# First attention: tokens split between the units, next keys at the pair's end, column terms four columns together

## The diff under test

The tokens of the next pair are split in five parts at units 7, 9, 11, 13 and 15, where before three parts stood at units 15, 16 and 17. The next pair's keys are made at the end of a pair: group 0 two units after the last, groups 1 and 2 ahead of the projection; the first pair's follow its queries. The column terms of a step are written four columns together, so that the copy reads them in order and writes runs of four.

```diff
--- before.py
+++ after.py
@@ -182,8 +182,8 @@
         a_q, a_k, a_v, a_qraw, a_ka, a_kb, a_ve, a_kae, a_rel, a_qa = (
             sem(n) for n in ("a_q", "a_k", "a_v", "a_qraw", "a_ka", "a_kb", "a_ve", "a_kae", "a_rel", "a_qa"))
-        a_qw, a_qb, a_xw = (
-            sem(n) for n in ("a_qw", "a_qb", "a_xw"))
+        a_qw, a_qb, a_xw, a_hi = (
+            sem(n) for n in ("a_qw", "a_qb", "a_xw", "a_hi"))
         a_s, a_nm, a_p, a_t, a_pta, a_o, a_own, a_on = (
             sem(n) for n in ("a_s", "a_nm", "a_p", "a_t", "a_pta", "a_o", "a_own", "a_on"))
@@ -265,12 +265,14 @@
         def position_terms(copy, cols, q):
-            got = ps[:, REL_BANKS[cols][q], 0:384].rearrange("p (k a x) -> p a k x", k=4, a=2 * G)
+            got = ps[:, REL_BANKS[cols][q], 0:384]
+            got = got.rearrange("p (a y k) -> p a y k", k=4, a=2 * G) if cols else \
+                got.rearrange("p (k a x) -> p a k x", k=4, a=2 * G)
             for r in range(HG):
                 rows = slice(64 * (r % 2) + 32 * cols, 64 * (r % 2) + 32 * cols + 32)
                 to = qs[rows, r // 2 * 2 * G:(r // 2 + 1) * 2 * G].rearrange("p a (y x) -> p a y x", x=W)
-                to = to.rearrange("p a y x -> p a x y") if cols else to
-                last = copy(to[:, :, 4 * q:4 * q + 4, :], got[32 * r:32 * r + 32])
+                to = to[:, :, :, 4 * q:4 * q + 4] if cols else to[:, :, 4 * q:4 * q + 4, :]
+                last = copy(to, got[32 * r:32 * r + 32])
             return last
         block = ctx.enter_context(nc.Block())
@@ -540,6 +542,33 @@
             V.tensor_copy(identb[:], ident[:]).then_inc(setup_dve, 1)
+            def tokens_split(it, nxt, part):
+                if part == 0:
+                    dve.wait_ge(a_v, 3 * it + 4)
+                    dve.wait_ge(ln_xt, 2 * it + 3)
+                    V.tensor_copy(xs[:, 0, 0:N], xt[:, 0, 0:N]).then_inc(a_hi, 1)
+                if part == 1:
+                    dve.wait_ge(a_hi, 2 * it + 1)
+                    V.tensor_tensor(xs[:, 1, 0:N], xt[:, 0, 0:N], xs[:, 0, 0:N].bitcast(F32), ALU.subtract)
+                if part == 2:
+                    dve.wait_ge(ln_xt, 2 * it + 4)
+                    V.tensor_copy(xs[:, 2, 0:N], xt[:, 1, 0:N]).then_inc(ln_hi, 1)
+                if part == 3:
+                    dve.wait_ge(ln_hi, it + 2)
+                    last = V.tensor_tensor(xs[R1:P, 2, 0:N], xt[R1:P, 1, 0:N], xs[R1:P, 2, 0:N].bitcast(F32), ALU.subtract)
+                    if not nxt:
+                        last.then_inc(ln_split, 1)
+                if part == 4 and nxt:
+                    dve.wait_ge(ln_xt_e, it + 2)
+                    V.tensor_copy(xs[:, 0, N:N + P], xt[:, 0, N:])
+                    V.tensor_copy(xs[:, 2, N:N + P], xt[:, 1, N:]).then_inc(a_hi, 1)
+                    dve.wait_ge(a_hi, 2 * it + 2)
+                    V.tensor_tensor(xs[:, 1, N:N + P], xt[:, 0, N:], xs[:, 0, N:N + P].bitcast(F32), ALU.subtract)
+                    V.tensor_tensor(xs[R1:P, 2, N:N + P], xt[R1:P, 1, N:], xs[R1:P, 2, N:N + P].bitcast(F32), ALU.subtract)\
+                        .then_inc(ln_split, 1)
             def body_a(it, nxt):
@@ -623,8 +652,8 @@
                         front_scale(*front, range(0, 3), [(ln_tr_e, it + 1)])
                     if u == 3:
                         front_scale(*front, range(3, front[2]))
-                    if 15 <= u < 18:
-                        front_split(it + 1, front[2], (a_v, 3 * it + 4), parts=(u - 15,))
+                    if u in (7, 9, 11, 13, 15):
+                        tokens_split(it, nxt, u // 2 - 3)
                 residual(it, (6, 7), o_proj, it, o_res)
             loop(dve, body_a)
@@ -1103,9 +1132,11 @@
                 product(ps[:, g, :], (CQ + g * P, CQ + g * P + P), xcols(0, N)).then_inc(a_q, 1)
+            def keys_of(g):
+                product(ps[:, 3 + g, :], (CK + g * P, CK + g * P + P), xcols(0, N)).then_inc(a_k, 1)
             def body_a(it, nxt):
-                for g in range(G):
-                    product(ps[:, 3 + g, :], (CK + g * P, CK + g * P + P), xcols(0, N)).then_inc(a_k, 1)
                 pe.wait_ge(o_res, 1 + it * 2)
@@ -1124,7 +1155,10 @@
                         at = 4 * step + k
                         for cols in range(2):
                             rows = q4.rearrange("p a (y x) -> p a y x", x=W)
-                            last = mm(ps[:, REL_BANKS[cols][step], 96 * k:96 * k + 96], relt[:, W * cols + at, :],
+                            to = ps[:, REL_BANKS[cols][step], 0:384]
+                            to = to.rearrange("p (a y k) -> p k a y", k=4, a=2 * G)[:, k] if cols else \
+                                to[:, 96 * k:96 * k + 96]
+                            last = mm(to, relt[:, W * cols + at, :],
                                       rows[:, :, :, at] if cols else rows[:, :, at, :], start=True, stop=True)
                     last.then_inc(a_rel, 1)
@@ -1174,6 +1208,10 @@
                         if u == UNITS:
                             pe.wait_ge(ln_split, it + 2)
                         queries(u - UNITS)
+                    if nxt and u == UNITS + 2:
+                        pe.wait_ge(a_p, base + UNITS)
+                        keys_of(0)
                     if u >= 4:
                         d, n = (u - 4) // 2, (u - 4) % 2
                         if n == 0:
@@ -1199,6 +1237,11 @@
                             pe.wait_ge(a_on, 1 + it * OUTS + u // 2 - 2)
                         front_turn_part(it + 1, u // 4 - 1, (ln_xt_e, it + 1))
+                if nxt:
+                    pe.wait_ge(a_pta, 1 + base + UNITS)
+                    for g in (1, 2):
+                        keys_of(g)
                 pe.wait_ge(a_on, 1 + it * OUTS + OUTS)
                 project(0, (6, 7))
@@ -1215,6 +1258,8 @@
             pe.wait_ge(ln_split, 1)
             for g in range(G):
                 queries(g)
+            for g in range(G):
+                keys_of(g)
             pe.wait_ge(setup_pool, 3)
             pe.wait_ge(setup_dve, 3)
```

## The program it belongs to

```python
B, H, W, DIM = (8, 16, 16, 192); NH = 12; HD = 16; WS = 14; N = WS * WS
h = layernorm(x, n1_w, n1_b)
win, pad_hw = window_partition(h, WS)          # 14 x 14 windows, borders padded
qkv = win.reshape(bw, N, DIM) @ qkv_w + qkv_b
...
attn = jnp.einsum('bqc,bkc->bqk', q * scale, k)
Rh = rel_pos_h[coords]; Rw = rel_pos_w[coords]
rel_h = jnp.einsum('bhwc,hkc->bhwk', r_q, Rh)
rel_w = jnp.einsum('bhwc,wkc->bhwk', r_q, Rw)
attn = attn + rel_h[:, :, :, :, None] + rel_w[:, :, :, None, :]
attn = softmax(attn); out = attn @ v; out = out @ proj_w + proj_b
x = shortcut + out
```

## Baseline

| | before |
|---|---|
| median of 3 runs | 961.5 us (959.38 to 962.42) |
| the profiled execution | 958.58 us, span 956.9 us |
| granted TensorE clock, mean | 0.97 of full speed |
| TensorE matmul busy | 872.8 us, 91% |
| VectorE busy | 473.1 us, 49% |
| ScalarE busy | 459.7 us, 48% |
| GpSimd busy | 180.3 us, 19% |
| chain that ended last | PE 73%, DVE 16%, issue 6%, ACT 3% |
| of the chain, copies of column terms (L273 on VectorE) | 4% |

### Profiler output for the unedited kernel

The page is one execution under the profiler, slowest core; times in us unless marked ns, Lnnn a source line. Parts: engine busy times, 40 slices in busy tenths (PEclk is TensorE's granted clock), DMA queues, the critical chain, the costliest instruction groups (busy, mean ns, idle before and its releaser), DMA issues.

```text
span 956.9 us, 14902 instructions
## 1 busy us (share of the span) xinstructions
PE 872.8 (91%) x5408; PEld 700.7 (73%) x5408; DVE 473.1 (49%) x1013; ACT 459.7 (48%) x937; POOL 180.3 (19%) x257
## 2 busy tenths in 40 slices
PE   2789979888997979999999899998999999998998
PEld 1765766586586658887888659985899669985898
DVE  4887497687757773346555640045201640055001
ACT  5877368458646834325444542434424543433322
POOL 3050022004000012115610340004200340015000
PEclk9999799979987999999999999999999999999999
DMA  7000000001000000001100300000000000000000
GB/s 193 1 27 13 1 11 26 0 0 33 0 1 0 1 27 22 11 12 34 46 1 1 116 1 1 1 17 0 0 0 0 16 0 0 0 16 1 1 1 17
DMA packets 12711, 15.50 MB, mean 16 GB/s; under 512 B 5312, under 2 KB 10560, under 8 KB 12544
## 3 DMA queue, kind: packets, MB, share of 16 engines
q1 hardware_dynamic: 10656, 9.46, 3.2%
q0 software_dynamic: 2016, 5.51, 2.1%
HBM read 13.39 MB, written 1.57 MB: 16 GB/s over the span
## 4 chain that ended last, share of the span: by engine, by line
PE 73%; DVE 16%; issue 6%; ACT 3%; DMA 1%; SPq 0%; DVEq 0%; POOL 0%; ACTq 0%; POOLq 0%
PE ps L221 20%; PE ps L1503 13%; PE ps L1430 6%; PE ps L1518 4%; PE ps L1169 4%; DVE area L273 4%; PE ps L1250 4%; PE ps L1092 3%; PE ps L1072 3%; PE ps L1288 2%; DVE room L577 1%; ACT area L882 1%; PE ps L1052 1%; DVE dstat L742 1%; PE ps L1209 1%
## 5 line engine op out<-in xcount | busy, mean ns | idle before, releaser
L221 PE MATMUL ps<-xs,ws 128*128 128x512 f32 x460 | 128.6, 425 | 13.3 <-DVE xs L500 9.1
L1503 PE MATMUL ps<-area 128*128 128x192 f32 x768 | 127.4, 326 | 0.0
L1503 PEld LDWEIGHTS ps<-area 128*128 128x128 f32 x768 | 124.8, 190 | 2.0 <-issue 0.5
L221 PE MATMUL ps<-ws,wx 128*128 128x512 f32 x480 | 116.2, 397 | 1.3 <-DVE ws L763 1.3
L221 PEld LDWEIGHTS ps<-xs,ws 128*128 128x128 f32 x460 | 88.2, 200 | 32.7 <-issue 8.9
L1020 ACT ACTIVATE area<-ps,bcol 128x512 f32<-128x512 f32 x96 | 65.7, 689 | 86.6 <-PE ps L221 86.6
L221 PEld LDWEIGHTS ps<-ws,wx 128*128 128x128 f32 x480 | 89.2, 188 | 22.8 <-DVE ws L763 3.0
L774 DVE TENSOR_TENSOR area<-ps,area 128x384 f32<-128x384 f32 x32 | 17.9, 558 | 177.8 <-PE ps L1503 177.8
L882 ACT ACTIVATE area<-ps,nm 112x196 f32<-112x196 f32 (+1 forms) x240 | 85.8, 442 | 33.6 <-DVE nm L608 33.6
L412 POOL TENSOR_TENSOR area<-area,dstat 128x512 f32<-128x512 f32 x32 | 33.0, 1042 | 273.8 <-DVE dstat L739 273.8
L608 DVE TENSOR_REDUCE nm<-ps 112x4 f32<-112x784 f32 (+1 forms) x72 | 62.8, 876 | 37.1 <-PE ps L1072 28.0
(11 more groups left out here) (171 smaller groups left out, 1423.8 us busy)
## 6 DMA issues: line engine op xcount, KB each, us to landing
stage<-in_wall POOLq DMA_DIRECT2D x42, 128.0 KB, 2.4
area<-in_w2e SPq DMA_DIRECT2D x1, 2304.0 KB, 8.4
out<-xres SPq DMA_DIRECT2D x4, 384.0 KB, 2.6
xres<-in_x SPq DMA_DIRECT2D x1, 1152.0 KB, 7.3
area<-in_wall SPq DMA_DIRECT2D x2, 512.0 KB, 6.0
area<-in_w2a SPq DMA_DIRECT2D x1, 576.0 KB, 3.8
room<-in_rel SPq DMA_DIRECT2D x4, 128.0 KB, 5.4
xres<-in_x SPq DMA_DIRECT2D x1, 384.0 KB, 3.2
```

What stands on the lines that cost most here:

```text
L221: last = mm(out_, l, r, start=n == 0, stop=n == len(pairs) - 1)
L1503: last = mm(ps[:, 4 + b, s * D:s * D + D], hTd[:, m, b * T + s * P:b * T + s * P + P], w2x[:, e * MC + m, :], start=m == 0, stop=m == MC - 1)
```

## On the chip

Faster: a run takes 3.5% less time than it did.

The kernel takes 928.8 us (median of 4 runs, 921.3 to 930.9) where the kernel before takes 962.0 us beside it (959.4 to 962.5): a ratio of 0.9647, 95% interval 0.960 to 0.969, 33 us faster.

The account below looks back on a forecast made before the run. VectorE was taken to set each pair's opening in the first attention, TensorE the units. Copies 16, borders 5, last pair's end 1, less 1 lost, sum to 21 us: 940.5 us, range 933 to 953.

Parts of the forecast that it names:

- The copies: Each pair's opening, first attention: VectorE's 16 column-term copies fall from 804 to about 550 ns, 4 us per pair, 16 in all.
- ScalarE's copies of the row terms: Pair openings: they end 3 us before the column copies and would start sooner, so nearly all the copy gain counts.
- TensorE's writes 16 bytes apart: Column terms: if these and the copies' runs of four go slower, openings grow 2 us each, 969 us; slower given 0.03.
- The borders between pairs: Three pair borders: projection ends about 1.3 us later, VectorE saves 3.0 us behind it, net some 1.7 us each, 5 us.
- The later end of the projection: Pair's end: moved keys, 5.05 us, fill the 1.79 us wait and the queries' 1.82 us wait goes; about 1.3 us later.
- VectorE's 3.0 us: Behind the projection: VectorE saves 1.46 us before scaling the keys and 1.57 us before the first copy.
- The split of the tokens: At pair ends: the queries' 1.82 us wait for the split goes; about 1 us gained at the last pair's end.
- 0 to 2 us lost again: Units where TensorE is the limit: the split's pieces moved there lose 0 to 2 us, entered as minus 1.
- The 1 us at the last pair's end: End of the last pair, first attention: about 1 us gained from the split.

## Looking back

### Why the prediction was wrong: the clock was counted at its lowered level

The direction was right and the range, 933 to 953 us, too high: 928.8 us were measured, 33 us less than before, where 21 were forecast. The largest single cause of the gain is the layout of the column terms: put into the kernel before alone, it took 13.9 us off (960.8 to 947.0 us), and one copy fell from 804 to 554 ns. In its profile the openings (first copy to first scores) took 12.3 us less and the borders between pairs, where the clock was higher, 3.2 us less, while the other stages took 3.6 us more in all (4.0 us more behind the last projection). The other 19 us come from waits of TensorE that went away, and with them from the clock.

- The copies. Forecast: 550 ns instead of 804, 16 us in all. Measured: 554 ns, and 14.0 us between first copies and first scores. The size held; the two missing microseconds are the first pair's opening of 10.5 us, in which the scores wait for ScalarE, which was still busy with the keys, and a TensorE that is now busy for 9.0 of an opening's 9.5 us, so that the copies wait 0.27 us for its terms. That ScalarE's copies of the row terms would start sooner came true only behind moved keys: with the new layout alone they started as late as before and ended last, and the openings took 10.15 us instead of 9.5.
- TensorE's writes 16 bytes apart were feared as the way to a slower kernel. They cost nothing that can be measured. Two steps, 32 matmuls of which 16 make such writes, take the same time in the kernel before and with the new layout alone:

```profile
115.78 4.45 PE L1127 MATMUL ps<-area,room 128*128 128x96 f32 x32
```

```profile
111.22 4.45 PE L1132 MATMUL ps<-area,room 128*128 128x96 f32 x32
```

  So does a single step behind a wait, in the new kernel and in the new kernel with the old layout:

```profile
103.00 2.38 PE L1161 MATMUL ps<-area,room 128*128 128x96 f32 x16 [0.95 <-DVE xres L511]
```

```profile
107.20 2.38 PE L1156 MATMUL ps<-area,room 128*128 128x96 f32 x16 [0.95 <-DVE xres L509]
```

  The Trainium skill, SBUF — State Buffer, "Door 1: The DMA port swizzle", says that any PSUM pattern that is not contiguous slows matmuls significantly; it did not for these, and the measurement decides.
- The borders between pairs. Forecast: the projection ends 1.3 us later because the keys stand before it (its terms, 5.05 - 1.79 - 1.82, give 1.4), VectorE saves 3.0 us behind it, 1.7 us net, 5 us in all. The later end of the projection is the step that failed. Counted from the pair's first scores it ended 2.6 us earlier, on average over the three pairs, though the keys stand before it. VectorE's 3.0 us came (from the projection's end to the first copy 3.7 us instead of 6.9), but the projection and the keys were counted at durations that TensorE's lower clock had set for most of them. The granted clock from projection to first copy was 0.71 at all three borders before and 1.00 at all three after, in one profiled execution of each. At full clock the projection takes 2.8 us instead of 5.0 (4.4 to 5.2 over the three borders) and the keys 3.8 instead of 5.05. These are some 3.5 us a border, 10 us in all. In the profiled executions the units and borders took 19.1 us less where 5 were forecast, and these 10 us are most of that difference.
- That it was the clock is shown by a run which only fills TensorE's 1.79 us wait before the projection of the kernel before with ten redundant matmuls: 954.0 us against 963.8, with a clock of 1.00 at every border and 8.4 us instead of 11.8 from projection to first copy. But filling this wait is not the only thing that raised the clock there. The three borders together took 35.4 us before and 25.3 with the redundant matmuls; with the wait left open they took 32.2 with the new layout alone, 32.2 with the new split alone, and 28.9 with both, in one profile of each. Why these two shorten the fall stays open.
- The split of the tokens. Forecast: 1.82 us at three borders and 1 us at the end, with 0 to 2 us lost again. Alone, in five parts between the earlier units, it took 10.5 us off the kernel before (960.8 to 950.3), and put back to units 15 to 17 it cost the new kernel 7 us (935.7). The border units got 2.1 us shorter, and the pieces between the earlier units cost nothing that can be seen; the rest differs from pair to pair and comes with other clocks, which is an inference from the stages and was not isolated. The 1 us at the last pair's end is not told from the clock: that stage took 53.1 us before and 51.5 in the new kernel, but also 51.4 in the new kernel with the old split.
- The start. Not forecast: the first pair's keys now follow its queries at once, where they stood behind the waits for VectorE's set-up, and the first copy starts 2.4 us earlier. With the keys put back it starts at 35.35 us again. Over all eight profiles it starts at 34.9 to 37.0 us with the old place of the keys and at 33.0 to 33.8 with the new.
- The keys themselves are the smallest part: with them alone put back to the opening the new kernel took 933.5 us, about 5 us more.

Undone one by one, the parts cost about 15 (copies), 7 (split) and 5 us (keys), 27 together, less than the 33 they bring. Only the first is clear of noise: the new kernel's own runs spread over 9.5 us, and the intervals of the other two overlap its own. How much of the overlap is clock stays open, as do the 7.7 us that the profiled execution lost behind the last projection in code that is the same: its clock was lower there (0.98 for 1.00), and among four runs of the new kernel the time falls from 930.9 to 921.3 us as the mean clock rises from 0.979 to 0.996.

### What to carry to other kernels

Before a matmul's duration goes into a sum, read the granted clock of its stretch: work at half clock is worth up to half less once a change fills the wait ahead of it, so such a change can pay twice. Even redundant matmuls in a short hole of TensorE can pay, and they are a cheap test of whether the clock is what costs. When four-byte results must be scattered, let the copy write runs of four and leave the scattering to the matmuls that write the results: their strided writes cost nothing here.

### What the runs showed of the hardware

- A wait of TensorE of only 1.79 us goes with a fall of the clock from 1.00 to 0.50 shortly behind it. At the first border of the kernel before TensorE had been busy for 1.53 of the 1.54 us ahead of the wait. Over the kernels measured here, the stretch from projection to first copy had a clock of 0.71 or 0.83 at 11 of 12 borders with the wait (before, layout alone, split alone, keys put back), and 1.00 at 12 of 12 borders where matmuls filled it (after, redundant matmuls, old layout, old split). How much of a border runs at 0.50 differs: 8.5, 10.2 or 11.8 us for the same work.
- VectorE copying 384 four-byte elements from PSUM to SBUF takes 804 ns when it writes single elements 64 bytes apart (and reads runs of 16) and 554 ns when it writes runs of four in every 64 bytes (and reads in order). ScalarE copies as many, written in runs of 64, in 470 ns.
- Matmuls of 96 four-byte results take as long when they write them 16 bytes apart in PSUM as side by side: 4.45 us for 32, 16 of them with such writes, in both cases.
- Four runs of one kernel differed by 9.5 us (930.9 to 921.3 us), in the order of their mean clocks (0.979 to 0.996), by more than the keys were worth.
